# The context of cross-attention arrives feature-first, and GpSimd subtracts its rounded part

### Which function is being tuned?

```python
def _L0_xattn_ref(query, key, value, Wq, bq, Wk, bk, Wv, bv, Wo, bo):
    q = query @ Wq.T + bq
    k = key @ Wk.T + bk
    v = value @ Wv.T + bv
    # split into 16 heads
    scores = jnp.einsum('bqhd,bkhd->bhqk', q, k) / np.sqrt(HEAD_DIM)
    out = jnp.einsum('bhqk,bkhd->bqhd', jax.nn.softmax(scores), v)
    return out @ Wo.T + bo

x = x + cross_attention_0(layernorm(x), ctx, ctx)      # ctx: (64, 128, 256)
x = x + shared_ffn(n) + top2_of_8_experts(n)           # n = layernorm(x)
x = x + cross_attention_1(layernorm(x), ctx, ctx)
x = x + two_self_attentions_and_top2_ffn(x)
```

### What was edited?

The host hands over the context as (2, 128, 64, 128): half of the features, feature, sequence, token. The load puts it in SBUF with features on the partitions. TensorE's fills 2 and 3 are gone, and the two tiles `R` serve eight fills per group. ScalarE copies the rounded high part from the loaded tile in SBUF instead of from PSUM, and GpSimd makes the low part from the two tiles in SBUF, ahead of its other work of that step. TensorE's keys and values wait for GpSimd's subtraction. The load of a later group waits for that subtraction too, where it waited for a transpose.

```diff
--- before.py
+++ after.py
@@ -87,9 +87,9 @@
     NM = NG * U
     N = NM * G
     XR = 2 // U
-    FILLS0 = [2, 3, 0, 1, 4, 5, 6, 7, 8, 9] if U == 1 else [0, 1, 4, 5, 6, 7, "R", 8, 9]
+    FILLS0 = [0, 1, 4, 5, 6, 7, 8, 9] if U == 1 else [0, 1, 4, 5, 6, 7, "R", 8, 9]
     FILLS1 = FILLS0 if U == 1 else [4, 5, 6, 7, 8, 9]
-    FIRST_FILLS = [2, 3, 0, 1] if U == 1 else [2, 0, 1, 3]
+    FIRST_FILLS = [None, None, 0, 1] if U == 1 else [2, 0, 1, 3]
     FPB = len(FILLS0) + len(FILLS1)
     GPB = 2 // U
 
@@ -152,7 +152,7 @@
         nT_hi = sb("nT_hi", [P, KC, T], F32R)
         nT_lo = sb("nT_lo", [P, KC, T], F32R)
         if U == 1:
-            ctx_in = sb("ctx_in", [P, 2, G, D], F32)
+            ctx_in = sb("ctx_in", [P, 2, KC, T], F32)
             cT_hi = sb("cT_hi", [P, KC, T], F32R)
             cT_lo = sb("cT_lo", [P, KC, T], F32R)
         else:
@@ -301,8 +301,8 @@
                     m = (i + 11) // G
                     if U == 1 and (i + 11) % G == 0 and ug_valid(m, turn):
                         if m >= 2:
-                            wait_apart(sp, fill_ready, fl(m - 2, 3, turn), sp_passed)
-                        sp.dma_start(ctx_in[:, m % 2, :, :], context[bass.ds(m * G + pos(turn, 2 * G), G)].rearrange("b t d -> t b d")).then_inc(ctx_loaded[m % 2], 16)
+                            wait_apart(sp, xT_lo_done, gr(2, m, turn, -4), sp_passed)
+                        sp.dma_start(ctx_in[:, m % 2, :, :], context[:, :, bass.ds(m * G + pos(turn, 2 * G), G), :].rearrange("c p b t -> p c (b t)")).then_inc(ctx_loaded[m % 2], 16)
 
                     m, stage = (i + 5) // G, (i + 5) % G
                     if ug_valid(m, turn):
@@ -363,16 +363,13 @@
                         wait(pe, n_ready, gr(G, m, turn))
                         for b in range(G):
                             last = pe.transpose(r[:, b * P:(b + 1) * P], n_tok[:, b, k * P:(k + 1) * P], ident[:, :])
-                    elif k in (2, 3):
-                        wait(pe, ctx_loaded[m % 2], at(m, 16, turn, 16 * (m // 2 + 1)))
-                        for b in range(G):
-                            last = pe.transpose(r[:, b * P:(b + 1) * P], ctx_in[:, m % 2, b, (k - 2) * P:(k - 1) * P], ident[:, :])
                     elif k in (4, 5, 6, 7):
                         t, c = (k - 4) // 2, k % 2
 
-                        if U == 1:
+                        if t == 0 and U == 1:
                             wait(pe, fill_freed, fl(m, 1, turn))
                         else:
+
                             wait(pe, xT_lo_done, gr(2, m, turn))
                         hi, lo = (nT_hi, nT_lo) if t == 0 else (cT_hi, cT_lo)
                         last = product(r[:, :], [((whi[:, u, t, kc, c * P:(c + 1) * P], wlo[:, u, t, kc, c * P:(c + 1) * P]),
@@ -502,11 +499,10 @@
                         return
                     u = m % U
                     r = R[fidx(m, k) % FPB % 2]
-                    if k in (0, 1, 2, 3):
+                    if k in (0, 1):
                         if U == 1:
-                            hi = nT_hi if k < 2 else cT_hi
                             wait(act, fill_ready, fl(m, k, turn))
-                            act.activation(hi[:, k % 2, :], r[:, :], ACT.Copy).then_inc(xT_hi_done, 1)
+                            act.activation(nT_hi[:, k, :], r[:, :], ACT.Copy).then_inc(xT_hi_done, 1)
                         else:
 
                             wait(act, fill_freed, fl(m, k, turn))
@@ -520,6 +516,15 @@
                                 wait(act, stacked[m % 2][half], at(m, STACK, turn, STACK * (m // 2)))
                         wait(act, fill_ready, fl(m, k, turn))
                         act.activation(parts[t][:, m % 2, c, 0, :], r[:, :], ACT.Identity, bias=bias[:, u, c:c + 1]).then_inc(part1_done, 1)
+
+                def context_hi(m, c, turn):
+                    if not ug_valid(m, turn):
+                        return
+                    wait(act, ctx_loaded[m % 2], at(m, 16, turn, 16 * (m // 2 + 1)))
+
+                    if m >= 1:
+                        wait(act, fill_ready, fl(m - 1, 9, turn))
+                    act.activation(cT_hi[:, c, :], ctx_in[:, m % 2, c, :], ACT.Copy).then_inc(xT_hi_done, 1)
 
                 def part2(m, k, turn):
                     if not ug_valid(m, turn):
@@ -553,7 +558,9 @@
                             act.activation(mT[:, (i + 1) % 2, :], X[0:PARTS * H, 0:P // 2].bitcast(BF16), ACT.Copy).then_inc(mT_done, 1)
                         if r == 0:
 
-                            if U == 1 or j > 0:
+                            if U == 1 and j < KC:
+                                context_hi(m, j, turn)
+                            elif j > 0:
                                 fill_out(m, FIRST_FILLS[j - (U - 1)], turn)
                         elif r in (1, 2):
                             k = 2 + 2 * r + j // 2
@@ -637,11 +644,10 @@
                         return
                     u = m % U
                     r = R[fidx(m, k) % FPB % 2]
-                    if k in (0, 1, 2, 3):
+                    if k in (0, 1):
                         if U == 1:
-                            hi, lo = (nT_hi, nT_lo) if k < 2 else (cT_hi, cT_lo)
-                            wait(dve, xT_hi_done, gr(4, m, turn, FILLS0.index(k) - 3))
-                            dve.tensor_tensor(lo[:, k % 2, :], r[:, :], hi[:, k % 2, :], ALU.subtract).then_inc(fill_freed, 1)
+                            wait(dve, xT_hi_done, gr(4, m, turn, k - 1))
+                            dve.tensor_tensor(nT_lo[:, k, :], r[:, :], nT_hi[:, k, :], ALU.subtract).then_inc(fill_freed, 1)
                         else:
                             wait(dve, fill_ready, fl(m, k, turn))
 
@@ -825,6 +831,10 @@
                         for c in range(KC):
                             wait(pool, xT_hi_done, gr(2, m, turn, c - 1))
                             pool.tensor_tensor(nT_lo[:, c, :], nT[:, c, :], nT_hi[:, c, :], ALU.subtract).then_inc(xT_lo_done, 1)
+                    if U == 1 and r == 0 and ug_valid(m, turn):
+                        for c in range(KC):
+                            wait(pool, xT_hi_done, gr(4, m, turn, c - 3))
+                            pool.tensor_tensor(cT_lo[:, c, :], ctx_in[:, m % 2, c, :], cT_hi[:, c, :], ALU.subtract).then_inc(xT_lo_done, 1)
                     part3(m, r, 0, turn)
                     if ub_valid(i + 2, turn):
 
@@ -1687,7 +1697,7 @@
         return {f"{name}_wq": headwise(wq), f"{name}_wk": headwise(wk), f"{name}_wv": wv, f"{name}_wo": wo,
                 f"{name}_bq": headwise_bias(bq), f"{name}_bk": headwise_bias(bk), f"{name}_bv": bv, f"{name}_bo": bo}
 
-    w = {"x": a["x"], "ctx": a["ctx_1024"]}
+    w = {"x": a["x"], "ctx": a["ctx_1024"].transpose(2, 0, 1).reshape(KC, P, B, P)}
     w.update(unit("attn0", a["L0_xattn_Wq"].T, a["L0_xattn_Wk"].T, a["L0_xattn_Wv"].T, a["L0_xattn_Wo"].T,
                   a["L0_xattn_bq"], a["L0_xattn_bk"], a["L0_xattn_bv"], a["L0_xattn_bo"]))
     proj, bias = a["L1_xattn_in_proj_w"], a["L1_xattn_in_proj_b"]
```

### Where does the old version spend its time?

How to read it: one execution, slowest core, us unless ns; L and a number is a source line. 1 busy time by engine, 2 the same in 40 slices (tenths; PEclk the granted TensorE clock), 3 DMA queues, 4 the chain that set the end, 5 groups by cost and what they waited for, 6 DMA issues and landing times. The chain is left out here.

```text
span 4240.8 us, 108288 instructions
## 1 busy us (share of the span) xinstructions
PE 3592.7 (85%) x32452; PEld 2892.1 (68%) x32453; DVE 2573.8 (61%) x5724; ACT 1710.2 (40%) x3522; POOL 1468.6 (35%) x2973
## 2 busy tenths in 40 slices
PE   5998993699899984888886599899999996579999
PEld 4666662589799973666664466667666674579998
DVE  4776767744344434776774467677676774964444
ACT  3554551133333332444453245454454543013333
POOL 2333337065233325555541333333332332501110
PEclk8999995599999996999998799999999998569999
DMA  8998984345222237999995789989999995433332
GB/s 120 147 146 131 145 126 149 119 97 114 71 75 76 75 88 138 169 166 163 171 153 96 87 115 116 117 109 119 107 117 115 113 117 85 143 97 93 95 93 85
DMA packets 719529, 493.82 MB, mean 116 GB/s; under 512 B 85082, under 2 KB 706522, under 8 KB 719338
## 3 DMA queue, kind: packets, MB, share of 16 engines
q1 hardware_dynamic: 683161, 438.57, 64.3%
q0 software_dynamic: 36176, 52.66, 5.0%
HBM read 192.79 MB, written 93.46 MB: 68 GB/s over the span
## 5 line engine op out<-in xcount | busy, mean ns | idle before, releaser
L539 ACT ACTIVATE mha_probs<-mha_ST 128x512 f32<-128x512 f32 x512 | 304.1, 594 | 384.4 <-PE mha_ST L414 382.1
L539 ACT ACTIVATE xattn_probs<-xattn_ST 128x512 f32<-128x512 f32 x512 | 303.9, 594 | 292.1 <-PE xattn_ST L414 291.4
L1567 DVE TENSOR_TENSOR experts_xT_lo<-experts_PX,experts_xT_hi 128x256 fp32r<-128x256 f32 x264 | 112.1, 424 | 481.8 <-ACT experts_xT_hi L1549 481.8
L1544 ACT ACTIVATE experts_hid<-experts_PH 128x512 f32<-128x512 f32 x264 | 157.9, 598 | 559.1 <-PE experts_PH L1504 559.1
L695 DVE TENSOR_REDUCE xattn_nmax<-xattn_S 128x4 f32<-128x512 f32 x512 | 346.4, 680 | 31.5 <-PE xattn_S L402 30.8
L695 DVE TENSOR_REDUCE mha_nmax<-mha_S 128x4 f32<-128x512 f32 x512 | 339.9, 681 | 31.8 <-PE mha_S L402 31.3
L1528 PE MATMUL experts_PY<-experts_wd_hi,experts_hT_hi 128*128 x1056 | 318.9, 302 | 0.1
L1528 PE MATMUL experts_PY<-experts_wd_lo,experts_hT_hi 128*128 x1056 | 297.5, 282 | 0.0
L1528 PE MATMUL experts_PY<-experts_wd_hi,experts_hT_lo 128*128 x1056 | 296.9, 281 | 0.0
L402 PE MATMUL mha_S<-mha_ks,mha_qs 96*128 96x128 bf16 x2048 | 214.5, 230 | 59.3 <-DMA mha_ks<-mha_k_parts 55.9
L414 PE MATMUL xattn_ST<-xattn_qs,xattn_ks 99*128 99x128 bf16 x2048 | 207.9, 225 | 63.3 <-DMA xattn_qs<-xattn_mT 63.3
(11 more groups left out here) (299 smaller groups left out, 10599.7 us busy)
## 6 DMA issues: line engine op xcount, KB each, us to landing
xattn_qs<-xattn_q_parts SPq DMA_DIRECT2D x384, 128.0 KB, 5.0
xattn_ks<-xattn_k_parts SPq DMA_DIRECT2D x384, 128.0 KB, 4.8
mha_qs<-mha_q_parts SPq DMA_DIRECT2D x384, 128.0 KB, 5.1
mha_ks<-mha_k_parts SPq DMA_DIRECT2D x384, 128.0 KB, 5.4
expert_rows_scratch<-experts_y_out SPq DMA_DIRECT2D x136, 128.0 KB, 1.9
xattn_ctx_in<-in_ctx SPq DMA_DIRECT2D x32, 512.0 KB, 5.6
x_scratch<-xattn_y_out SPq DMA_DIRECT2D x128, 128.0 KB, 4.9
route_x_in<-x_scratch SPq DMA_DIRECT2D x32, 512.0 KB, 4.5
```

Of the source, the lines that this page charges most:

```text
L539: act.activation(probs[:, i % 2, HB * j:HB * j + HB, :].rearrange("p h q -> p (h q)"), ST[j % 2][:, :], ACT.Exp, scale=float(HD) ** -0.5). ...
L1544: act.activation(hid[:, i % 2, :], PH[i % 2][:, :], ACT.Gelu).then_inc(gelu_done, 1)
L1567: dve.tensor_tensor(xT_lo[:, k, :, :].rearrange("p c t -> p (c t)"), PX[k][:, 0:D], xT_hi[:, k, :, :].rearrange("p c t -> p (c t)"), ALU.s ...
```

### How fast was the old version?

| | |
|---|---|
| median of 3 runs | 4245.18 us (4237.62 to 4249.18) |
| span of the profiled execution, first to last instruction | 4240.8 us |
| TensorE busy | 3592.7 us, 85% |
| VectorE busy | 2573.8 us, 61% |
| ScalarE busy | 1710.2 us, 40% |
| GpSimd busy | 1468.6 us, 35% |
| mean granted TensorE clock | 0.893 of full speed |
| both cross-attention phases | about 1,300 us of the span |

### What happened to the run time?

Faster: a run takes 0.77% less time than it did.

| | before | after |
|---|---|---|
| median, one chip | 4242.56 us (9 runs, 4215.02 to 4255.97) | 4205.23 us (9 runs, 4197.94 to 4214.76) |
| profiled execution: time, span | 4245.18 us, 4240.8 us | 4202.41 us, 4200.6 us |
| first cross-attention, first to last use of the residual bias | 97.3 to 653.2 us: 555.9 us | 98.0 to 617.1 us: 519.1 us |
| second cross-attention, the same | 1699.4 to 2304.3 us: 604.9 us | 1668.7 to 2266.0 us: 597.3 us |

The ratio is 0.9923, 95% interval 0.9905 to 0.994, so the kernel became 0.8% faster, against 4215 us forecast. The second cross-attention of the kernel before runs to about 2,305 us, and not to 2,265 us as said above.

A forecast was written before the change was run, and what follows sets the result against it. The prediction took TensorE, with VectorE behind it, to bound the two cross-attention phases. A gross gain of 38 us less 8 us gave 30 us, from 4245 to 4215 us, range 4188 to 4242.

The forecast's parts named there:

- TensorE bounds both phases, and the rest is mostly waits on transfers: Both cross-attention phases: TensorE busy 234 of 280 us and 173 of 200 us, VectorE behind it, the rest mostly transfer waits.
- Two sets of transposes are 1.0 us per group, with VectorE's relief 1.2 us, 38 us in all: Context transposes off TensorE, 31 us over 32 groups; overlapping VectorE's saving, so 1.2 us per group gross, 38 us.
- VectorE's relief: Same step of each group: VectorE loses two subtractions of 0.68 us, 1.4 us per group, 44 us, overlapping TensorE's saving.
- GpSimd's work is mostly hidden: GpSimd's two new subtractions per group, near 1.16 us each, come ahead of the rounded maxima, which wait for VectorE anyway.
- The 75 us feared for the case that it all stands in the way: GpSimd's 2.3 us per group land whole ahead of the rounded maxima in both phases: 75 us against 38 saved, 4282 us.
- The second phase gains less: Second cross-attention: TensorE already waits 41.3 us for the maxima's transfer and 16.5 us for GpSimd's rounded maxima, so gains are weaker.
- the 8 us taken off for it: Deduction for the weaker second phase, GpSimd's added work in its chain and shorter groups meeting the stacked parts' transfers sooner.
- 30 us net, 4215 us: Whole kernel: 38 us gross less 8 us gives 30 us, taking 4245 us to 4215 us.

### Why the time came out as forecast though most of the reason was another

**The main cause.** The kernel became 0.77% faster mostly because TensorE stopped loading the instructions of its loop again. Before, the loop of eight steps in the first cross-attention, 1,622 TensorE instructions, lay so in the instruction stream that each turn loaded 9 blocks of 16 KB; at the branch TensorE stood for 3.8 and then 2.1 us, the granted clock fell (0.72 in the 12 us around these holes), and a step of 9.1 us took 16.4 to 17.3 us. The changed kernel loads none, because its shorter code puts the loop elsewhere. With the unchanged work and nothing but 112 satisfied waits ahead of the loop, the kernel took 4216.6 us against 4227.9 us (ratio 0.9957), and with 160 it took 4216.1 us against 4233.8 us (0.9936), both intervals wholly below 1; with 40, where the loop still reloads, it took 4250.1 us (1.0038). The changed kernel with its loop moved by 100 instructions reloaded after three of five branches and lost nearly all of its gain (0.9988). By the ratios, 0.43 and 0.64% of a gain of 0.73 to 0.77% are placement; by medians on one chip, 17.7 of 26.8 us. In the profiles five turns went from 379.5 to 345.1 us by placement alone, 34 us where the spans of the two kernels differ by 40 us. That is what it costs in an execution that reloads in every turn; the medians show less, 11.4 and 17.7 us.

The Trainium skill, Runtime: NRT & Kernel Launch, section Instruction fetch mechanics, says that TensorE's instruction memory holds 128 KiB, refilled in blocks of 16 KiB or 256 instructions, and that a taken branch whose target lies outside the current window of two pages has to fetch the target first. The traces agree on the blocks: the packets are of 16 KB, one per 254 instructions. They do not agree on the window of two pages: the branch back over 1,622 instructions ran in ten turns of two moved loops without one packet. An estimate by that page's sizes: 1,622 instructions lie on 7 or on 8 blocks, by where they begin, and on 8 blocks one more fetched ahead is more than the memory holds, which would be the 9 packets per turn. No trace shows where the blocks begin, so this explanation of why the place matters is argued; that it matters is shown.

**The forecast point by point.**

- *TensorE bounds both phases, and the rest is mostly waits on transfers.* For the second phase that holds: 41.3 us of 500. For the first the reasoning missed. The waits on transfers came to 6.8 us over five turns of the first loop. The largest idle time of TensorE there stood under the releaser "issue", 24.2 us: 17.9 us ahead of the scores and 6.3 us ahead of the context's transposes. The forecast puts nothing down for it. The steps one by one, five of about 16.8 us beside others of 9.1 us, show a cost of the loop's turn and not of any work in it.

```profile
PE xattn_S L402 <- issue: 17.9, 5, 3.8
PE xattn_ST L414 <- DMA xattn_qs<-xattn_mT: 6.8, 6, 2.0
PE xattn_R L369 <- issue: 6.3, 5, 2.1
```

- *Two sets of transposes are 1.0 us per group, with VectorE's relief 1.2 us, 38 us in all.* This step failed in size. An undisturbed first step went from 9.1 to 8.6 us, so 0.5 us per group. TensorE then waits for VectorE instead: in the changed kernel's step it sits 1.03 us ahead of turning the maxima, and over the five turns this wait is 10.3 us, against 5.5 us in each of the two kernels with all transposes and a loop that does not reload, 0.5 us more per group:

```profile
323.65 0.22 PE L462 MATMUL xattn_X<-identb,xattn_mparts 128*48 128x128 bf16 x1 [1.03 <-DVE xattn_o_tok L716]
```

The third step of a group, where TensorE waits for transfers, took 9.5 and 10.0 us on average with the old work and a moved loop, and 10.1, 10.2 and 10.0 us in three profiles of the changed work, so it may take back some of the rest. Five turns without reloads took 345.1 and 349.7 us with the old work, 346.0 and 347.4 us with the changed one, and 344.8 us with the context's subtractions back on VectorE: neither the transposes nor VectorE's relief shows there. Timed, the work comes to 9 us of the forecast 38 (4216.1 against 4207.0 us on one chip), and the intervals of the two overlap, so it is not told from nothing.
- *GpSimd's work is mostly hidden.* Right as far as the runs show. One subtraction took 1.28 us against 1.16 us assumed, and with the two subtractions on VectorE the kernel was no faster: ratio 0.9953 to the kernel before, against 0.9923 and 0.9927 in two other sets of runs with them on GpSimd. TensorE's wait for GpSimd's rounded maxima, over 500 us of the second phase, did grow, from 16.5 us to 21.8 and 19.0 us in two profiles, but it was 19.8 us without the subtractions on GpSimd as well. The 75 us feared for the case that it all stands in the way did not come.
- *The second phase gains less.* Right in direction: it gained nothing that can be told from its own spread, and nothing is known of the 8 us taken off for it. From first to last marker it took 604.9 us before, 597.3 and 608.7 us in two profiles of the changed kernel, and 597.6 to 612.9 us in profiles of the old work with the loop moved.
- *30 us net, 4215 us.* The sum came near the measured 37 us because an overlooked gain of about the size of the overrated one stood in its place. It was luck: a right number for a mostly wrong reason, and the gain would have been missing had the loop lain elsewhere. With the same work removed and the loop moved by 100 instructions, where it reloads in some turns, the kernel took 4223.0 us against 4227.9 us.

### What carries over to other kernels?

When a kernel with a long hardware loop gains or loses some per cent by a small edit, look at the instruction queue inside the loop before crediting the edit: packets there, and "issue" holes that come once per turn, are a cost of where the loop lies. Compare steps of the same kind one by one, and not only sums of waits. To test it, move the loop with instructions that do nothing, in both directions, before and after the edit.

### What did the runs show of the hardware that was not expected?

- A TensorE loop of 1,622 instructions took 68.6 to 69.9 us a turn in nine of ten turns where it lay well (74.4 us in the tenth), and 74.9 to 76.9 us in its first place, with 9 loads of 16 KB per turn. A shift of 112 instructions, and of 160, was all the difference.
- One place need not give the same in each turn: the changed kernel moved by 100 stood still after three of five branches back, and its times spread over 48 us (4203 to 4251), against 17 and 30 us in two sets of runs of the changed kernel in place and 17 us for the old loop moved by 40, which reloads in every turn of its profile. The kernel before spread over 41, 40 and 34 us in its three sets. That its faster executions skip some reloads would fit this, and also its granted clock, which was 0.896 on average in the eight fastest of 25 runs and 0.893 in the eight slowest; it is not shown, as its profile is of one execution.
- The exact rule of which places reload stays open. The old loop reloads in its first place and moved by 40, and not moved by 112 or 160. That fits a loop of 1,622 instructions that lies, by the estimate above, on eight blocks of 256 in the first two and on seven in the others, but no trace shows where the blocks begin, nor why the changed kernel moved by 100 reloads in some turns only.
